# The last half tile of a post-norm layer pair: mean from bf16 copies, blocks shared by two engines, halves stored apart

### Which function is being tuned?

```python
# x: [8, 4096, 1024] f32; one sequence per core
def ln(x): return (x - mean(x)) / sqrt(var(x) + 1e-5)      # over the 1024 features
g, v, d = x @ Wg + bg, x @ Wv + bv, x @ Wd + bd
h = linear_scan(sigmoid(g) * tanh(v), a=0.001 + 0.998 * sigmoid(d))   # h[s] = a[s] h[s-1] + b[s]
y = ln(x + h)
yp = y shifted by one position, zero first
xr, xk = mu_r * y + (1 - mu_r) * yp, mu_k * y + (1 - mu_k) * yp
out = ln(y + sigmoid(xr @ W_r.T) * (square(relu(xk @ W_k.T)) @ W_v.T))
```

### What does the change do?

It changes the last tile alone. `rend` and the output tensor hold the last tile as two halves, each with its 8 blocks side by side, and the host puts them in order. In the second half the pair sums are gone: ScalarE copies each block to bf16 (`zcb`) after it squares it, and TensorE sums eight copies in place of four pair sums. ScalarE loads the table of Ln ahead of the first squares, and copies mean and reciprocal deviation to SBUF (`muy`). VectorE centres and scales six blocks of each half, but centres all eight of the first half; GpSimd takes blocks 6 and 7. VectorE centres the first half two blocks at a time between gated groups and scales it after the last one. The stores are six: four by SyncE, two by ScalarE.

```diff
-        def over4(t):
-            return bass.AP(t, 0, [[N, 128], [0, 4], [1, H]])
+        def rhalf(k, n, h):
+            return rend[:, h * 4 * N + k * H:h * 4 * N + (k + n) * H]
+
+        def rblocks(k, n, h):
+            return rhalf(k, n, h).rearrange("p (k n) -> p k n", k=n)
+
+        def over(t, n):
+            return bass.AP(t, 0, [[N, 128], [0, n], [1, H]])
+
+        def over_muy(first, n):
+            return bass.AP(muy, first, [[2 * N, 128], [0, n], [1, H]])
+
+        zcb = acc[:, :].bitcast(BF16)
 
...
-            yl = yt[LAST].rearrange("p (k n) -> p k n", k=NB)
-            for h in range(2):
-                for j in range(2):
-                    sp.wait_ge(s_end_app, 2 * h + j + 1)
-                    sp.dma_start(out=yl[:, 4 * j:4 * j + 4, cols(h)],
-                                 in_=halves(rend, 4 * j, 4, h)).then_inc(s_end_out, 16)
+            def store_end(h, lo, hi, count):
+                first = h * 4 * N + lo * H
+                sp.wait_ge(s_end_app, count)
+                sp.dma_start(out=yt[LAST][:, first:first + (hi - lo) * H],
+                             in_=rhalf(lo, hi - lo, h)).then_inc(s_end_out, 16)
+
+            store_end(0, 0, 4, 1)
+            store_end(0, 4, 6, 2)
+            store_end(1, 0, 3, 3)
+            store_end(1, 3, 6, 4)
             for i in range(2):
                 for h in range(2):
                     sp.wait_ge(s_yo[i][h], 16 * (T // 2 - i))
-            sp.wait_ge(s_end_out, 64)
+            sp.wait_ge(s_end_out, 4 * 16)
+            sp.wait_ge(s_end_outg, 2 * 16)
...
-                zb = half(rend, k, h)
-                g.tensor_tensor(out=zb, in0=zb, in1=half1(k, h), op=ALU.add).then_inc(s_res, 1)
-
-            def pair_half(h, k):
-                g.wait_ge(s_res, 8 * LAST + 8 * h + 4 + k + 1)
-                g.tensor_tensor(out=half(zs, k, h), in0=half(rend, k, h), in1=half(rend, 4 + k, h),
-                                op=ALU.add).then_inc(s_zs, 1)
+                g.tensor_tensor(out=rhalf(k, 1, h), in0=rhalf(k, 1, h), in1=half1(k, h),
+                                op=ALU.add).then_inc(s_res, 1)
+
+            def scale_pool(h, lo, n):
+                g.wait_ge(s_end_rc, h + 1)
+                g.tensor_tensor(out=rblocks(lo, n, h), in0=rblocks(lo, n, h), in1=over_muy(N + h * H, n),
+                                op=ALU.mult).then_inc(s_end_appg, 1)
 
             for h in range(2):
                 for k in range(NB - h):
                     res_half(8 * h + k)
-                    if h == 1 and 4 <= k < 6:
-                        pair_half(h, k - 4)
+            g.wait_ge(s_rend, 1)
+            g.wait_ge(s_end_sub, 4)
+            scale_pool(0, 6, 2)
+            g.wait_ge(s_end_mc, 2)
+            g.tensor_tensor(out=rblocks(6, 2, 1), in0=rblocks(6, 2, 1), in1=over_muy(H, 2),
+                            op=ALU.subtract).then_inc(s_end_subg, 1)
+            g.wait_ge(s_end_subg, 1)
+            scale_pool(1, 6, 2)
...
+                if t == LAST:
+                    a.wait_ge(s_yo[t % 2][0], 16 * (t // 2))
+                    a.wait_ge(s_yo[t % 2][1], 16 * (t // 2))
+                    a.activation(out=rend[:, :].rearrange("p (h k n) -> p h k n", h=2, k=NB)[:, :, k, :],
+                                 in_=bank[gidx % 6][:, :].rearrange("p (h n) -> p h n", h=2),
+                                 func=AF.Sigmoid).then_inc(s_r, 1)
+                    return
...
+            a.activation(out=warm[:, :], in_=eps[:, :], func=AF.Ln)
+
             def square_half(h, k, n, added, count):
                 a.wait_ge(added, count)
                 if h == 0 and k == 0:
                     a.wait_ge(s_stat, 2 * T - 1)
-                a.activation(out=halves(zqb, k, n, h), in_=halves(rend, k, n, h), func=AF.Square).then_inc(s_zq, 1)
+                a.activation(out=halves(zqb, k, n, h), in_=rblocks(k, n, h), func=AF.Square).then_inc(s_zq, 1)
 
             def statistics(h):
                 a.wait_ge(s_end_st, h + 1)
                 a.activation(out=endv[:, cols(h)], in_=pm[h][:, 0:H], func=AF.Square).then_inc(s_end_sq, 1)
+                a.activation(out=muy[:, h * H:(h + 1) * H], in_=pm[h][:, 0:H], func=AF.Copy).then_inc(s_end_mc, 1)
                 a.wait_ge(s_end_var, h + 1)
                 a.activation(out=endv[:, cols(h)], in_=endv[:, cols(h)], func=AF.Ln,
                              bias=eps[:, 0:1]).then_inc(s_end_ln, 1)
                 a.wait_ge(s_end_ln, h + 1)
                 a.activation(out=pq[h][:, 0:H], in_=endv[:, cols(h)], func=AF.Exp,
                              scale=-0.5).then_inc(s_end_rs, 1)
-
+                a.activation(out=muy[:, N + h * H:N + (h + 1) * H], in_=endv[:, cols(h)], func=AF.Exp,
+                             scale=-0.5).then_inc(s_end_rc, 1)
+
+            a.wait_ge(s_xk, 8 * T)
             for k in range(0, NB, 2):
                 square_half(0, k, 2, s_res, 8 * LAST + k + 2)
             statistics(0)
+            def copy_half(k, n):
+                a.activation(out=zcb[:, k * H:(k + n) * H], in_=rhalf(k, n, 1), func=AF.Copy).then_inc(s_end_zc, 1)
+
+            a.wait_ge(s_zqs, 2 * T - 1)
             for k in range(0, 6, 2):
                 square_half(1, k, 2, s_res, 8 * LAST + 8 + k + 2)
+                copy_half(k, 2)
             square_half(1, 6, 1, s_res, 8 * LAST + 8 + 7)
+            copy_half(6, 1)
             square_half(1, 7, 1, s_rend, 1)
+            copy_half(7, 1)
             statistics(1)
+            for h, lo in ((0, 6), (1, 6)):
+                a.wait_ge(s_end_appg, h + 1)
+                a.dma_start(out=yt[LAST][:, h * 4 * N + lo * H:(h + 1) * 4 * N],
+                            in_=rhalf(lo, NB - lo, h)).then_inc(s_end_outg, 16)
...
 
-            def centre_half(h, j):
-                zb = halves(rend, 4 * j, 4, h)
-                v.tensor_tensor(out=zb, in0=zb, in1=over4(pm[h]), op=ALU.subtract).then_inc(s_end_sub, 1)
-
-            def scale_half(h, j):
+            def centre_half(h, lo, n):
+                v.wait_ge(s_end_mc, h + 1)
+                v.tensor_tensor(out=rblocks(lo, n, h), in0=rblocks(lo, n, h), in1=over(pm[h], n),
+                                op=ALU.subtract).then_inc(s_end_sub, 1)
+
+            def scale_half(h, lo, n, count):
                 v.wait_ge(s_end_rs, h + 1)
-                v.wait_ge(s_end_sub, 2 * h + j + 1)
-                zb = halves(rend, 4 * j, 4, h)
-                v.tensor_tensor(out=zb, in0=zb, in1=over4(pq[h]), op=ALU.mult).then_inc(s_end_app, 1)
-
-            def pair_first(k):
+                v.wait_ge(s_end_sub, count)
+                v.tensor_tensor(out=rblocks(lo, n, h), in0=rblocks(lo, n, h), in1=over(pq[h], n),
+                                op=ALU.mult).then_inc(s_end_app, 1)
+
+            def pair_half(k):
                 v.wait_ge(s_res, 8 * LAST + 4 + k + 1)
                 if k == 0:
                     v.wait_ge(s_stat, 2 * T - 1)
-                v.tensor_tensor(out=half(zs, k, 0), in0=half(rend, k, 0), in1=half(rend, 4 + k, 0),
+                v.tensor_tensor(out=half(zs, k, 0), in0=rhalf(k, 1, 0), in1=rhalf(4 + k, 1, 0),
                                 op=ALU.add).then_inc(s_zsv, 1)
 
             for j in range(6):
                 gated_half(j)
             for j in range(6, 10):
                 gated_half(j)
-                pair_first(j - 6)
+                pair_half(j - 6)
             gated_half(10)
             variance_half(0)
-            gated_half(11)
-            centre_half(0, 0)
-            gated_half(12)
-            centre_half(0, 1)
-            gated_half(13)
-            scale_half(0, 0)
-            gated_half(14)
+            for j in range(11, 15):
+                gated_half(j)
+                centre_half(0, 2 * (j - 11), 2)
             gated_half(15)
             v.wait_ge(s_om, 8 * LAST + 16)
-            v.tensor_tensor(out=half(rend, 7, 1), in0=half(rend, 7, 1), in1=half1(7, 1),
+            v.tensor_tensor(out=rhalf(7, 1, 1), in0=rhalf(7, 1, 1), in1=half1(7, 1),
                             op=ALU.add).then_inc(s_rend, 1)
-            v.wait_ge(s_res, 8 * LAST + 15)
-            v.tensor_tensor(out=half(zs, 2, 1), in0=half(rend, 2, 1), in1=half(rend, 6, 1),
-                            op=ALU.add).then_inc(s_zsv, 1)
-            v.wait_ge(s_rend, 1)
-            v.tensor_tensor(out=half(zs, 3, 1), in0=half(rend, 3, 1), in1=half(rend, 7, 1),
-                            op=ALU.add).then_inc(s_zsv, 1)
-            scale_half(0, 1)
+            scale_half(0, 0, 4, 2)
+            scale_half(0, 4, 2, 3)
             variance_half(1)
-            centre_half(1, 0)
-            centre_half(1, 1)
-            scale_half(1, 0)
-            scale_half(1, 1)
+            centre_half(1, 0, 3)
+            centre_half(1, 3, 3)
+            scale_half(1, 0, 3, 5)
+            scale_half(1, 3, 3, 6)
...
-            def stat_half(h):
-                if h == 0:
-                    p.wait_ge(s_app, 2 * (2 * T - 1))
-                else:
```

(46 more changed lines are left out.)

### Where does the old version spend its time?

The page is one execution under the profiler, slowest core; times in us unless marked ns, Lnnn a source line. Parts: engine busy times, 40 slices in busy tenths (PEclk is TensorE's granted clock), DMA queues, the critical chain, the costliest instruction groups (busy, mean ns, idle before and its releaser), DMA issues.

```text
span 703.5 us, 11758 instructions; the slowest of 8 cores (701.6 to 703.5 us)
## 1 busy us (share of the span) xinstructions
PE 682.2 (97%) x3172; PEld 316.4 (45%) x3233; DVE 501.5 (71%) x507; ACT 468.0 (67%) x712; POOL 379.1 (54%) x360
## 2 busy tenths in 40 slices
PE   6999999999999999999999999999999999999993
PEld 2444444444444444444444444444444444444472
DVE  3643768696867858888878779484876948578477
ACT  0546667767667585666769595885949579494753
POOL 0484785585775948778651725519063371816242
PEclk9999999999999999999999999999999999999997
DMA  8997177969787999134142431607134070521033
GB/s 237 237 165 118 39 108 102 230 128 192 167 164 144 185 214 229 59 105 119 32 166 75 140 101 61 181 0 210 32 120 121 17 225 0 170 72 82 39 121 121
DMA packets 41200, 88.37 MB, mean 126 GB/s; under 512 B 3504, under 2 KB 5552, under 8 KB 39344
## 3 DMA queue, kind: packets, MB, share of 16 engines
q1 hardware_dynamic: 32016, 70.31, 33.6%
q0 software_dynamic: 9120, 17.30, 17.6%
HBM read 71.35 MB, written 33.55 MB: 149 GB/s over the span
## 4 chain that ended last, share of the span: by engine, by line
PE 94%; DMA 2%; issue 1%; SPq 1%; DVE 1%; DVEq 0%; ACT 0%; ACTq 0%
PE b L874 45%; PE b L902 45%; DMA bpk_s<-bpk 2%; PE b L942 1%; PE b L857 1%; SPq L242 1%; PE psq L917 0%; PE psm L911 0%; PE psm L915 0%; DVE r L795 0%; DVEq L107 0%; SPq L248 0%; DVE r L785 0%; PE psq L954 0%; DVE wvb L624 0%
## 5 line engine op out<-in xcount | busy, mean ns | idle before, releaser
L662 DVE TENSOR_TENSOR_SCAN z<-aa,carry,sg 128x512 f32<-128x512 f32 x56 | 82.2, 1470 | 48.5 <-ACT aa L487 36.0
L902 PE MATMUL b<-kab,wob 128*128 128x512 bf16 x439 | 97.4, 379 | 0.5
L874 PE MATMUL b<-xbf,wgb 128*128 128x512 bf16 x369 | 89.4, 379 | 3.5 <-DVE wgb L624 2.4
L874 PE MATMUL b<-xbf,wvb 128*128 128x512 bf16 x367 | 87.9, 379 | 1.6 <-DVE wvb L624 1.2
L874 PE MATMUL b<-xbf,wdb 128*128 128x512 bf16 x369 | 88.3, 379 | 0.4
L520 ACT ACTIVATE rl<-b 128x512 f32<-128x512 f32 x64 | 37.9, 594 | 74.1 <-PE b L902 68.2
L405 POOL TENSOR_TENSOR r<-r,y1a 128x512 f32<-128x512 f32 x32 | 37.1, 1182 | 91.8 <-DVE r L727 91.8
L483 ACT ACTIVATE aa<-b,bpk_s 128x512 f32<-128x512 f32 x64 | 44.0, 687 | 44.7 <-PE b L874 43.6
L352 POOL TENSOR_TENSOR z<-z,xres 128x512 f32<-128x512 f32 x40 | 66.9, 1672 | 8.8 <-POOL carry L345 8.0
L902 PEld LDWEIGHTS b<-kab,wob 128*128 128x128 bf16 x448 | 43.8, 98 | 52.9
L480 ACT ACTIVATE b<-b,bpk_s 128x512 f32<-128x512 f32 x64 | 42.1, 658 | 33.1 <-PE b L874 32.1
(11 more groups left out here) (129 smaller groups left out, 1266.7 us busy)
## 6 DMA issues: line engine op xcount, KB each, us to landing
y1d<-z SPq DMA_DIRECT2D x14, 1024.0 KB, 7.0
yt<-r SPq DMA_DIRECT2D x14, 1024.0 KB, 4.7
xres<-xt SPq DMA_DIRECT2D x48, 256.0 KB, 6.1
z<-y1d SPq DMA_DIRECT2D x32, 256.5 KB, 7.4
y1a<-y1d SPq DMA_DIRECT2D x24, 256.5 KB, 7.7
xbf<-xt POOLq DMA_DIRECT2D x8, 512.0 KB, 11.7
y1a<-xt SPq DMA_DIRECT2D x8, 256.0 KB, 8.1
wrb<-xt SPq DMA_DIRECT2D x8, 256.0 KB, 13.9
```

Source lines behind the costliest of these rows:

```text
L662: v.tensor_tensor_scan(out=zcols(t, k, k + 1), data0=ring(aa, u, 2), data1=ring(sg, u, 2), initial=carry[:, k:k + 1], op0=ALU.mult, op1=AL ...
L874: mm = p.matmul(out=bank[b + gi][:, :], lhsT=wt(w, k, kc), rhs=blk(xin[t % 3], kc), start=(kc == 0), stop=(kc == NB - 1))
L902: mm = p.matmul(out=bank[gidx % 6][:, :], lhsT=wt(w, k, kc), rhs=blk(rhs, kc), start=(kc == 0), stop=(kc == NB - 1))
```

### What were the times without the change?

| | |
|---|---|
| time, median of 3 (lowest to highest) | 705.03 us (704.68 to 706.14) |
| the profiled execution: its time; its span on the slowest core | 705.17 us; 703.5 us |
| spans of the 8 cores | 701.6 to 703.5 us |
| PE / DVE / ACT / POOL busy, share of the span | 97% / 71% / 67% / 54% |
| PE busy, 680 to 690 us / 690 to 694 us / 694 to 703.5 us | 10.00 / 1.79 / 0.00 us |
| DVE busy in the same stretches | 8.06 / 3.90 / 5.08 us |
| ACT busy in the same stretches | 4.97 / 1.59 / 1.04 us |
| POOL busy in the same stretches | 7.11 / 1.91 / 0.00 us |
| granted TensorE clock in the same stretches | 1.00 / 1.00 / 0.60 |

### What was predicted before the run?

With nothing left to overlap at the end, a chain through the second half's statistics, VectorE's normalization and the last store sets the span. Gains 0.7 + 1.15 + 0.1 = 1.95 us, taken as 1.8: 703.2 us, range 702.4 to 704.4.

### Faster or slower?

The kernel needs nearly the same time, 0.31% less.

The changed kernel takes 703.05 us (median of 9 runs) beside 705.23 us of the kernel before on the same chip: a ratio of 0.9969, 95% interval 0.9959 to 0.9979, or 2.2 us faster.

A forecast was written before the change was run, and what follows sets the result against it.

The forecast's parts named there:

- ScalarE, with its new copies, would set the second half's mean, 0.7 us earlier: Up to the statistics: ScalarE, ending near 692.6, releases TensorE in place of VectorE's pair sums; mean squared at 693.0, 0.7 us won.
- The early table: Up to the statistics: with the 1.28 us table load early, the second half's squares start near 687.8, not 688.68.
- VectorE would be off the path without its pair sums: Up to the statistics: VectorE sheds a 1.2 us scale and two pair sums; its residual is done near 691.2.
- Sharing the blocks would win 1.15 us, and GpSimd would not end last: After the statistics: VectorE's six blocks take 1.76 us per pass, 1.15 us won; GpSimd's two end with or before VectorE.
- The stores would gain 0.1 us: At the last store: a quarter smaller, landing about 3.5 us after issue, but following two others; only 0.1 us counted.
- The strongest way to the other side: In the end stretch: GpSimd slower beside VectorE, 1.7 us per operation, and stores landing late eat the gain, giving 705.3 us.
- its second half, late stores: In that counter-case: the ScalarE queue's stores land late, 4 us after an issue at 698.5.

### Why was the prediction right?

**The outcome.** The forecast was 703.2 us, faster; 703.05 was measured beside 705.23, a ratio of 0.9969 (0.9959 to 0.9979). The main cause is that the second half's mean comes 1.26 us sooner behind the first half's and that the stretch of centring and scaling behind it is 1.08 us shorter; the tail of stores then takes about 0.7 us back in the median core. Each gain was undone by itself: without the early table load, or with pair sums in place of the copies, the ratio to the kernel before rose to 0.9991 or more, and with all eight blocks on VectorE to 0.9984. (Below, the stretch between the two squared means runs from ScalarE's squaring of the first half's mean to that of the second half's, and the tail from VectorE's last end to the end of the core's span; both are medians of eight cores.)

**ScalarE, with its new copies, would set the second half's mean, 0.7 us earlier.** Right in mechanism, short in size. The stretch between the two squared means fell from 8.45 to 7.19 us, 1.26 us. The start of the squares was placed well (2.32 us behind the first squared mean forecast, 2.23 measured). The terms that were mis-sized are what follows: paired squares and copies took 0.52 us from start to start, not 0.57, and single ones 0.31, not 0.36, so ScalarE ended 6.67 us behind the first squared mean and not 7.12. The matmuls behind it took 0.51 us and not 0.4, which gives 0.1 us back. The Trainium skill, ScalarE: Activation LUTs, section "What ACT_TABLE_LOAD costs", says that ACTIVATEs back to back overlap by about 93 ns; the trace agrees, with 0.52 us from start to start of instructions of 0.61 us. For the distance before, the prediction took the slowest core's 8.29 us, where the cores' median is 8.45.

**The early table was counted as the gain, the rest as making room.** The runs show that neither shortens this stretch alone. The kernel before with the table loaded early kept 8.37 us between the means, because ScalarE then stood idle for the residuals of GpSimd and VectorE, 2.04 us at one place. The changed kernel without the early load had 8.46 us, because ScalarE ran without a gap behind the load. Only together did they give 7.19. The load is a wait of 1.28 us whose removal pays only where ScalarE is the last to arrive. The Trainium skill, in the same section, gives 1283 ns for the load and another 1380 ns for a drain; the load agrees, but taking it out shortened the stretch by 1.27 us alone, so no drain shows on the path here.

**VectorE would be off the path without its pair sums.** Right: its last residual was done 5.55 us behind the first squared mean, where 5.7 was forecast and ScalarE took 6.67. GpSimd's part was not weighed: its two pair sums stood ahead of its last residual, which ended 6.2 us behind the first squared mean with them and 5.0 us without. With pair sums on both engines put back into the changed kernel the stretch was 9.04 us, and 7.94 when GpSimd's scaling was also held until they were done. The bf16 copies summed on TensorE (eight in place of four pair sums) are thus worth 0.75 us of this stretch by themselves, and they save a further 1.10 us that the new place of GpSimd's scaling, beside VectorE's pair sum, would have cost. What it is worth by itself to move VectorE's scale of the first half behind its last gating was not measured; that move and all else in the change but the copies lie between the 8.37 us with the early load alone, in the kernel before, and these 7.94. The Trainium skill, GPSIMD Engine Reference, section "8. Key points", says that GpSimd contends for SBUF with VectorE instructions that have two SBUF inputs; the trace agrees, with 1.40 us in place of 0.41 for a pair sum (two inputs from SBUF) beside a GpSimd scale, and with 1.81 us for VectorE's six blocks with one input from PSUM beside GpSimd's pass, where 2.35 us for eight blocks without such company come to 1.76.

**Sharing the blocks would win 1.15 us, and GpSimd would not end last.** Right: 1.08 us where VectorE centres and scales six blocks and GpSimd two. Six blocks took 1.81 us per pass against 1.76 forecast, GpSimd's passes 1.26 us, and it ended 0.64 us before VectorE. With all eight blocks given back to VectorE the stretch was 5.48 us, the tail no shorter, and the launch took 703.82 us, a ratio of 0.9984.

**The stores would gain 0.1 us.** This step failed. The tail grew from 4.00 to 4.71 us in the median core; only on cores 0 and 1, which ended 2.3 us apart, was it 3.72 and 3.86. Among cores within 0.4 us of their neighbour it grew by about 0.4 us, from 4.16 to 4.47 us before to 4.56 to 4.92 after. In the changed kernel, on core 4, 694 to 701 us in 40 slices:

```profile
core 4 of [0, 1, 2, 3, 4, 5, 6, 7], span 701.1 us
DMA  9998999999974999999899799999894665100000
GB/s 187 164 187 176 328 375 269 269 257 234 176 164 94 386 281 316 351 351 252 205 193 293 269 410 392 398 369 263 228 228 123 211 246 211 35 18 0 0 0 0
```

and on core 0 in the same stretch:

```profile
core 0 of [0, 1, 2, 3, 4, 5, 6, 7], span 701.5 us
DMA  9999997999349993000002899998999998999100
GB/s 398 374 398 421 421 421 281 386 374 386 117 187 398 398 386 129 0 0 0 0 0 105 334 404 421 386 439 299 363 410 386 427 439 351 386 421 386 35 0 0
```

Engines just as busy move about half at many places on core 4, whose neighbour stores at the same moment. The price of a store had been read as a landing time of 3.5 us, the median of the four on one core; the last of them took 3.9 us there, and 3.3 to 4.1 us over the eight cores. In the changed kernel six stores follow each other where four did, and they landed after 3.2 to 4.7 us on the six cores that were close to their neighbour, with medians of 4.1 to 4.3 us on SyncE's queue. With the old layout of the output, in pieces of 1 KB, the tail was still 4.49 us, so piece length explains a part at most. With the first half's three stores left out it was 4.25, and a pair 0.15 us apart still had 4.79 and 4.74. So the earlier stores explain a part at most, too. The Trainium skill, HBM Reference, section "Specifications (TRN2)", says that two cores of a pair share their memory's bandwidth, with about 358 GB/s for each. The nine profiles agree in direction: the tails are 3.56 to 4.43 us where neighbours ended 0.75 us or more apart and 4.10 to 5.45 where they ended within 0.41. They do not agree in size: without the first half's stores both cores of the pair 0.15 us apart fell to about 200 GB/s at once, well under that share. No run here moved one core against its neighbour, so this cause is read from the cores' own scatter and not shown by an experiment; why the rate falls so low stays open.

**Why the sum still came out.** By luck, in part: 0.7 us where 1.26 was due, and a gain of 0.1 where 0.7 was lost, nearly cancel. By the traces the sum is 1.6 us, near the 1.8 predicted; the measured 2.2 has an interval from 1.5 to 2.9 us. **The strongest way to the other side**, GpSimd at 1.7 us per pass, did not come about; its second half, late stores, did in part, though on SyncE's queue as much as on ScalarE's.

### What carries over to other kernels?

When several engines feed one statistic, write down when each would be done if the others were free: here taking away a table load of 1.28 us, or the pair sums and the scale ahead of it, was worth nothing alone and 1.26 us together. Moving work to GpSimd was cheap beside VectorE instructions that read PSUM (1.81 us where 1.76 was due) and dear beside one that read two SBUF operands (1.40 us in place of 0.41). The tail of last stores differs from core to core by more than such a change gains, so read it on every core, with its neighbour's timing, and compare cores that are equally close to their neighbour.

### What was not expected of the hardware?

One GpSimd pass of 1.26 us stretched a VectorE pair sum of 0.41 us to 1.40 us: it lost 0.99 us in an overlap of 1.12 us. In the kernel before, the pair sums of the first half took 0.43 to 0.62 us in a stretch where GpSimd added residuals without a gap. And the last stores of a core varied from 3.56 to 5.45 us of tail with the distance to the neighbour's end, a spread larger than any term that this change was made for.
